# Folding the rarely taken passes of a graph kernel into its hops, reordering two engines in the drain, and pairing the last hop's groups

**Profile.** The page is one execution under the profiler, slowest core; times in us unless marked ns, Lnnn a source line. Parts: engine busy times, 40 slices in busy tenths (PEclk is TensorE's granted clock), DMA queues, the critical chain, the costliest instruction groups (busy, mean ns, idle before and its releaser), DMA issues. The chain is left out here.

```text
span 1885.8 us, 40567 instructions
## 1 busy us (share of the span) xinstructions
PE 1408.1 (75%) x10014; PEld 1282.0 (68%) x10014; DVE 1581.5 (84%) x6059; ACT 1343.1 (71%) x6481; POOL 1134.1 (60%) x1204
## 2 busy tenths in 40 slices
PE   1366888888887737688788878774158898888887
PEld 1256788888887637587777777764146787777776
DVE  5665999999996526589999999898259999999998
ACT  0489899999995336699999989986245565555551
POOL 3577777777740067777777766000477777777750
PEclk8578999999998957799999999998579999999999
DMA  2122333333331221134555545336324556655654
GB/s 57 41 60 75 90 105 107 105 107 107 104 87 51 73 66 54 53 95 113 145 150 143 141 135 146 91 105 181 94 75 131 155 158 161 162 157 154 164 145 130
DMA packets 302424, 211.00 MB, mean 112 GB/s; under 512 B 29448, under 2 KB 283207, under 8 KB 302167
## 3 DMA queue, kind: packets, MB, share of 16 engines
q1 hardware_dynamic: 264248, 130.25, 24.8%
q0 software_dynamic: 37920, 77.74, 15.3%
HBM read 130.62 MB, written 77.25 MB: 110 GB/s over the span
## 5 line engine op out<-in xcount | busy, mean ns | idle before, releaser
L2026 POOL DMA_INDIRECT ec_raw<-x,src_col x391 | 369.9, 946 | 280.9 <-issue 278.8
L1430 POOL DMA_INDIRECT eb_raw<-sums,src_col x391 | 376.5, 963 | 250.4 <-issue 233.7
L1430 POOL DMA_INDIRECT early_raw<-in_x,src_col x383 | 363.7, 950 | 127.3 <-issue 120.3
L2065 PE MATMUL ec_sum_ps<-ec_ring,ec_select 128*128 x1568 | 219.9, 290 | 47.1 <-DVE ec_stage L2215 37.1
L2065 PEld LDWEIGHTS ec_sum_ps<-ec_ring,ec_select 128*128 128x128 f32 x1568 | 196.7, 196 | 83.8 <-issue 77.2
L1482 PE MATMUL eb_sum_ps<-eb_ring,eb_select 128*128 x1568 | 219.4, 291 | 43.6 <-issue 31.3
L1482 PEld LDWEIGHTS eb_sum_ps<-eb_ring,eb_select 128*128 128x128 f32 x1568 | 199.5, 202 | 58.5 <-issue 55.2
L1482 PE MATMUL ea_sum_ps<-ea_ring,ea_select 128*128 x1568 | 208.0, 285 | 15.9 <-DVE ea_select L1832 6.1
L1482 PEld LDWEIGHTS ea_sum_ps<-ea_ring,ea_select 128*128 128x128 f32 x1568 | 194.6, 199 | 21.8 <-issue 20.2
L2099 ACT ACTIVATE ec_turned<-ec_turn_ps 128x512 f32<-128x512 f32 x98 | 58.5, 597 | 193.1 <-PE ec_turn_ps L2042 193.1
L1457 PE MATMUL ea_prod_ps<-w_t,ea_turned 128*128 128x129 f32 x784 | 122.6, 304 | 94.4 <-ACT ea_turned L1528 83.3
(11 more groups left out here) (322 smaller groups left out, 3992.8 us busy)
## 6 DMA issues: line engine op xcount, KB each, us to landing
sums<-ea_stage SPq DMA_DIRECT2D x98, 256.0 KB
x<-eb_stage SPq DMA_DIRECT2D x98, 256.0 KB
ec_stage<-x SPq DMA_DIRECT2D x196, 128.0 KB
eb_x_in<-in_x SPq DMA_DIRECT2D x97, 256.0 KB
out<-ec_stage SPq DMA_DIRECT2D x97, 256.0 KB
early_raw<-in_x,src_col POOLq DMA_INDIRECT x391, 2.4
eb_raw<-sums,src_col POOLq DMA_INDIRECT x391
ec_raw<-x,src_col POOLq DMA_INDIRECT x391
```

Source lines behind the costliest of these rows:

```text
L1430: nc.gpsimd.indirect_dma_start(out=raw[:, at * D:(at + 1) * D], out_offset=None, in_=source, in_offset=bass.IndirectOffsetOnAxis(ap=c.src_ ...
L2026: nc.gpsimd.indirect_dma_start(out=raw[:, at * D:(at + 1) * D], out_offset=None, in_=x2, in_offset=bass.IndirectOffsetOnAxis(ap=c.src_col[ ...
L2065: return pe.matmul(sum_ps[n % 2][:, r * D:(r + 1) * D], select[n % 2][:, 2 * r + j, :], ring[:, bass.ds(where, D)], **flags)
```

**Old kernel.**

| what | value |
|---|---|
| median of 3 runs | 1894.55 us (1888.82 to 1894.82) |
| profiled execution | 1887.48 us, span 1885.8 us |
| busy in the span | PE 75%, DVE 84%, ACT 71%, GpSimd (POOL) 60% |
| last hop, GpSimd gathers (L2026) | x391, 946 ns each |
| last hop, PE sums by destination (L2065) | x1568, 290 ns each |
| last hop, DVE selection (L2196) | x98, 1481 ns each |
| last hop, DVE combining (L2203) | 340 ns each, four a step |
| last hop, DVE statistics (L2181) | 280 ns each, four a step |
| last hop, DVE bias (L2209), addition (L2215) | 672 and 675 ns each |

**Task.**

```python
h = jnp.maximum(_layernorm(x, axis=-1), 0.0)
h = proj(expmap0(h))
for W, b in ((W1, b1), (W2, b2)):              # hgcn_conv, twice
    h = proj(mobius_add(proj(mobius_matvec(W, h)), proj(expmap0(b))))
    msg = edge_weight[:, None] * logmap0(h)[src]
    h = proj(expmap0(jax.ops.segment_sum(msg, dst, num_segments=N)))
    h = proj(expmap0(jax.nn.relu(logmap0(h))))
x = x + h
h = jnp.maximum(_layernorm(x, axis=-1), 0.0)
msg_in = (edge_attr_2[:, :, None] * h[src][:, None, :]).reshape(E, 2 * 128)
return x + jax.ops.segment_sum(msg_in @ W_l1.T + b_l1, dst, num_segments=N)
```

**Change tried.** The general-only blocks are gone: their programs are now functions, called inside the hop's own block in the branch that runs only when the flag is set, where all five engines then meet on a semaphore. In the first two hops, at steps past 98, PE makes the second product before the sums and DVE makes the selection at the start of its step. In the last hop the factor groups are 49 pairs, with four buffers of factors in place of three and eight of turned rows in place of ten. The diff leaves changes of indentation out.

```diff
-def hyper_pass(nc, c, name, layer, source, table, normed):
-    with semaphores(nc, name) as sem, ExitStack() as ctx:
+def node_programs(nc, c, name, new_sem, layer, source, table, normed):
+    with ExitStack() as ctx:
+        def sem(n):
+            return new_sem(f"{name}_{n}")
...
-        with nc.Block() as block:
-            @block.sync
-            @general_only(c)
-            def _(sp):
+        def program_sp(sp):
...
+        return program_sp, program_pool, program_pe, program_dve, program_act
...
 # fused_hop, fast_pe
             if 1 <= step <= NQ:
                 multiply(step - 1)
+            if step > NQ:
+                for p in plan.at(plan.back, step):
+                    multiply_again(p)
             for n in plan.at(plan.seg, step):
                 sum_up(n, numbers.pop(n))
             if step < NQ:
                 turn(step)
-            for p in plan.at(plan.back, step):
-                multiply_again(p)
+            if step <= NQ:
+                for p in plan.at(plan.back, step):
+                    multiply_again(p)
...
 # fused_hop, fast_dve
+            chosen = plan.at(plan.seg, step + 1)
+            if step > NQ:
+                for n in chosen:
+                    choose(n)
+                    meanwhile()
             back = plan.at(plan.back, step - 1)
...
-            for n in plan.at(plan.seg, step + 1):
-                choose(n)
-                meanwhile()
+            if step <= NQ:
+                for n in chosen:
+                    choose(n)
+                    meanwhile()
...
 # last_hop
-    plan = Plan([2, 3] + [4] * 22 + [3, 2], tail=3, last_links=2, after=-1)
-    PARTS, RAWS, TURNS, STAGES = 3, 8, 10, len(stage)
+    plan = Plan([2] * 49, tail=3, last_links=2, after=-1)
+    PARTS, RAWS, TURNS, STAGES = 4, 8, 8, len(stage)
...
 # edge_pass
+        node_sp, node_pool, node_pe, node_dve, node_act = nodes(sem)
+        met = sem("met")
...
+        def general(eng, node_program, slow):
+            node_program(eng)
+            eng.sem_inc(met, 1)
+            eng.wait_ge(met, 5)
+            slow(eng)
...
-        def either(eng, slow, fast):
+        def either(eng, node_program, slow, fast):
             is_slow = eng.value_load(c.slow[0:1, 0:1], min_val=0, max_val=1)
             with eng.If(is_slow > 0):
-                slow(eng)
+                general(eng, node_program, slow)
             with eng.Else():
                 fast(eng)
...
 # build
-            hyper_pass(nc, c, "la", 0, x, table, True)
-            edge_pass(nc, c, "ea", table, dram["dst_rows"], sums, fused=...)
-        hyper_pass(nc, c, "lb", 1, sums, table, False)
-        edge_pass(nc, c, "eb", table, dram["dst_rows"], agg, fused=...)
-        residual_pass(nc, c, "rs", agg, x, x2, wide)
-        edge_pass(nc, c, "ec", wide, dram["dst_rows"], sums, out, x2)
+            edge_pass(nc, c, "ea", ..., lambda sem: node_programs(nc, c, "la", sem, ...), fused=...)
+        edge_pass(nc, c, "eb", ..., lambda sem: node_programs(nc, c, "lb", sem, ...), fused=...)
+        edge_pass(nc, c, "ec", ..., lambda sem: residual_programs(nc, c, "rs", sem, ...), out, x2)
```

More of the change, by code:

```diff
@@ new lines, in program_sp, with load, store, step @@
+        def program_sp(sp):
+            def load(i, par):
+                if not (isinstance(i, int) and i < 2):
+                    sp.wait_ge(turned_ps, GQ * (i - 1))
+                    if normed:
+                        sp.wait_ge(lifted, GQ * (i - 1))
+                    else:
+                        sp.wait_ge(squared, GQ * (i - 1))
+                        sp.wait_ge(squared_too, GQ * (i - 1))
+                if has_tail and isinstance(i, int) and i == NGRP - 1:
+                    first = GT * P * i
+                    whole, some = divmod(N - first, GT)
+                    sp.dma_start(rows[par][whole:whole + 1, 0:some * D], source[first + whole * GT:N, :].rearrange(
+                        "(p t) d -> p (t d)", p=1)).then_inc(tail_loaded, 16)
+                    sp.wait_ge(tail_loaded, 16)
+                    sp.dma_start(rows[par][0:whole, :], source[first:first + whole * GT, :].rearrange(
+                        "(p t) d -> p (t d)", t=GT)).then_inc(loaded[par], 16)
+                else:
+                    sp.dma_start(rows[par][:, :], source[bass.ds(GT * P * i, GT * P), :].rearrange(
+                        "(p t) d -> p (t d)", t=GT)).then_inc(loaded[par], 16)
+            def store(i):
+                sp.wait_ge(finished, GQ * (i + 1))
+                sp.dma_start(table[bass.ds(GT * P * i, GT * P), :].rearrange("(p t) d -> p (t d)", t=GT),
+                             made[:, :]).then_inc(stored, 16)
+            def step(h, par, first=False):
+                load(2 * h + (2 + par), par)
+                if not first:
+                    store(2 * h + par - 1)
+            load(0, 0)
+            load(1, 1)
+            for par in range(2):
+                step(0, par, par == 0)
+            with sp.Fori(1, NGRP // 2 - 2) as h:
+                for par in range(2):
+                    step(h, par)
+            for par in range(2):
+                step(NGRP // 2 - 2, par)
+            for i in range(NGRP - 3, NGRP):
+                store(i)
+            sp.wait_ge(stored, 16 * NGRP)
@@ new lines, in program_pool, with squares, bias_parts, step @@
+        def program_pool(pool):
+            g = nc.gpsimd
+            def squares(h, par):
+                i = 2 * h + par
+                if not normed:
+                    pool.wait_ge(loaded[par], 16 * (h + 1))
+                    at_least(pool, summed, i - 1)
+                for k in range(POOL_SQ):
+                    if normed:
+                        pool.wait_ge(lifted, GQ * i + k + 1)
+                    have = row_sq[par] if normed else rows[par]
+                    g.tensor_tensor(quad(row_sq[par], k), quad(have, k), quad(have, k), ALU.mult).then_inc(
+                        squared, GQ - POOL_SQ + 1 if k == POOL_SQ - 1 else 1)
+            def bias_parts(i, par):
+                pool.wait_ge(factors, i + 1)
+                at_least(pool, finished, GQ * i)
+                for k in range(GQ):
+                    g.tensor_tensor(tiles(quad(bias_part, k)), under(c.bias[layer][:, :], 4), over(cols(be, k), D),
+                                    ALU.mult).then_inc(biased, 1)
+                for k in range(GQ):
+                    pool.wait_ge(scaled, GQ * i + k + 1)
+                    pool.wait_ge(biased, GQ * i + k + 1)
+                    g.tensor_tensor(quad(made, k), quad(made, k), quad(bias_part, k), ALU.add).then_inc(finished, 1)
+            def step(h, par):
+                i = 2 * h + par
+                squares(h, par)
+                if not (isinstance(i, int) and i == 0):
+                    bias_parts(i - 1, 1 - par)
+            for par in range(2):
+                step(0, par)
+            with pool.Fori(1, NGRP // 2) as h:
+                for par in range(2):
+                    step(h, par)
+            bias_parts(NGRP - 1, (NGRP - 1) % 2)
@@ new lines, in program_pe, with turn, multiply, step @@
+        def program_pe(pe):
+            def turn(h, par, k):
+                q = GQ * (2 * h + par) + k
+                if normed:
+                    pe.wait_ge(centred, q + 1)
+                elif k == 0:
+                    pe.wait_ge(loaded[par], 16 * (h + 1))
+                at_least(pe, relued, q - 1)
+                for r in range(4):
+                    last = pe.transpose(turn_ps[(k + par) % 2][:, r * P:(r + 1) * P],
+                                        rows[par][:, (4 * k + r) * D:(4 * k + r + 1) * D], c.ident[:, :])
+                last.then_inc(turned_ps, 1)
+            def multiply(h, par, k):
+                i = 2 * h + par
+                q = GQ * i + k
+                slot = (k + par) % 2
+                pe.wait_ge(relued, q + 1)
+                at_least(pe, copied, q - 1)
+                for r in range(4):
+                    r_t = turned[slot][:, r * P:(r + 1) * P]
+                    last = pe.matmul(prod_ps[slot][:, r // 2, (r % 2) * (D + 1):(r % 2 + 1) * (D + 1)], r_t,
+                                     c.w_t[layer][:, :], start=True, stop=True)
+                last.then_inc(multiplied, 1)
+            def step(h, par):
+                for k in range(GQ):
+                    turn(h, par, k)
+                    if k:
+                        multiply(h, par, k - 1)
+                multiply(h, par, GQ - 1)
+            for par in range(2):
+                step(0, par)
+            with pe.Fori(1, NGRP // 2) as h:
+                for par in range(2):
+                    step(h, par)
@@ new lines, in program_act, with take_turned, lift, square @@
+        def program_act(act):
+            TANH_AT, LOG_AT = 2, GQ - 2
+            def take_turned(h, par, k):
+                q = GQ * (2 * h + par) + k
+                slot = (k + par) % 2
+                act.wait_ge(turned_ps, q + 1)
```

(226 more changed lines are left out.)

772 lines of the change are left out of this document (212 added, 560 removed).

**Forecast.** Bounds: a ring of PE, DVE and ACT in the first drain, ACT in the second, DVE in the last hop. First drain -5, second -1, blocks -8, last hop -3 sum to -17 us: 1878 us, range 1864 to 1892.

**Outcome.** The kernel now needs 1.4% less time.

The kernel took 1862.84 us, the median of four runs (1860.21 to 1866.42), against 1893.1 us for the kernel before. The estimated ratio is 0.9857 with a 95% interval of 0.9841 to 0.9874, that is 27 us less where 17 were forecast; the two medians by themselves lie 30 us apart. The profiled execution took 1862.24 us, its span 1860.5 us against 1885.8.

A forecast was written before the change was run, and what follows sets the result against it.

The forecast's parts named there:

- The reordered drain of the first hop: First hop's drain: product ahead of sums, select ahead of bias saves 0.5 us in some ten steps, -5 us.
- the ring over DVE's select: First hop's drain: PE, DVE and ACT wait for one another, about 4 us a step; opened, about 3.5 us.
- The second hop's drain: Drain of the second hop: ACT is busy nearly throughout, so the reorder brings only -1 us.
- The blocks: Between hops: one block costs an estimated 2.5 us; three go, all on the path, -8 us.
- The pairs: Last hop: 49 chains instead of 26, DVE becomes the bound; 33 - 16 - 20 = -3 us.
- the added operations: Last hop: added chains of 17 small operations, counted at 85 ns each, 1.45 us a chain, +33 us of DVE work.
- idle time: Last hop: DVE's idle time, 18 us in 400, takes about half of the added work, entered as -20 us.
- the shorter lag: Last hop: message lag falls from seven steps to three, moving four steps from the end into the idle start, -16 us.
- The feared way to the slower side: Last hop: each added operation costs DVE 162 ns, 63 us instead of 33, near 1908 us; slower by over 0.3%: 0.09.

**Why the direction was right, which steps held and which missed.**

**The outcome and its main cause.** The change took 27 us off 1893.1. Each part alone, put into the kernel before, gave: reordered drains 11 us (ratio 0.9941), merged blocks 10 us (0.9945), pairs 3 us (0.9985; its interval, 0.9969 to 1.0001, takes in no change at all). Their product is 0.9871, inside the interval of the whole change (0.9841 to 0.9874). So the two reordered drains are the largest part and the three removed blocks nearly as large. Within the drains PE's order is what counts: in the first hop's even steps the evictions follow one another every 3.52 us instead of 3.92, and in its first steps PE's clock dips less (0.95 instead of 0.83). The forecast was 17 us, and the measured median lies 1 us under the low end of the range it gave; the ratio, applied to the 1894.55 us that the forecast started from, gives 1867 us, inside it.

**The reordered drain of the first hop: right pace, wrong ring, mis-sized term.** The forecast was that select, sums, second product, scaling and bias follow one another in a ring, that the new order opens it, and that this brings 0.5 us in some ten steps, 5 us. The whole kernel gained 10 us with PE's product put first alone (the select still last on DVE), 6 us with DVE's select put first alone, and 11 us with both. The evictions of the first drain split these gains, here from the same eviction on in each kernel:

| order | first eight steps (PE busy, clock) | next eight (PE busy, PE idle) | last four |
|---|---|---|---|
| old | 41.2 us (31.6, 0.83) | 31.3 us (24.6, 6.7) | 12.9 us |
| DVE's select first alone | 37.1 us (27.9, 0.95) | 31.2 us (24.6, 6.6) | 12.9 us |
| PE's product first alone | 36.6 us (27.9, 0.95) | 28.2 us (22.9, 5.3) | 13.4 us |
| both | 35.5 us (27.7, 0.95) | 28.1 us (22.9, 5.3) | 14.9 us |

The next eight are the even steps that the forecast looked at, and its pace held: 4 us a step against 3.5 were forecast, 3.92 and 3.52 us measured. But the ring over DVE's select is not what set the pace: with the select made early it stayed at 3.90 us, with PE's order alone it fell to 3.52. The idle stretches ahead of PE's sums are 1.05 to 1.23 us long in the old order whether the profile names the select or "issue", and as long where the select was ready well before. Timeline of the kernel before, where the select ends at 627.55 us:

```profile
626.07 1.48 DVE L1832 TENSOR_TENSOR ea_select<-ea_held_ps,rel 128x1280 f32<-128x1280 f32 x1
627.08 1.06 PE L1467 MATMUL ea_again_ps<-w_t,ea_turned 128*128 128x128 f32 x8
...
629.22 2.21 PE L1482 MATMUL ea_sum_ps<-ea_ring,ea_select 128*128 x16 [1.08 <-issue]
```

With the product first, PE's sums of a step take 1.95 us instead of 2.1 to 2.3, and its idle stretches, now ahead of the product, are 0.8 to 1.0 us. So PE's own sequence sets the even steps. What PE does in those idle stretches, and why they and the sums get shorter, the runs don't show.

The size missed because the first drain gave 6.8 us with the reorder alone and 8.9 us in the whole change (6.7 in the kernel after with a longer chain added in its last hop). The forecast left out the first steps of the drain, where the factors of the last group are still being made and ACT loads a table for its tanh. They brought 5.7 us, the even ones 3.2, and the last four lost 2.0. Of the 5.7 us, 3.9 are PE's busy time for the same matrix products, with the clock at 0.95 instead of 0.83; with DVE's select first alone it is 3.7 of 4.1 us. In one of these steps the old order took 9.4 us from one eviction to the next (587.05 to 596.47 us), the new one 5.95 us. Timeline of the kernel before in that step:

```profile
587.05 0.61 ACT L1577 ACTIVATE ea_stage<-ea_sum_ps 128x512 f32<-128x512 f32 x1
587.68 1.28 ACT L1608 ACT_TABLE_LOAD   x1
...
589.68 1.22 PE L1493 MATMUL ea_sum_ps<-ea_ring,ea_select 128*128 x4 [1.49 <-issue]
590.69 3.19 PE L1482 MATMUL ea_sum_ps<-ea_ring,ea_select 128*128 x14
592.35 0.23 ACT L1608 ACTIVATE ea_th<-ea_arg 128x28 f32<-128x28 f32 x1 [3.39 <-DVEq L1702]
...
593.68 1.74 PE L1467 MATMUL ea_again_ps<-w_t,ea_turned 128*128 128x128 f32 x8
```

The 14 matrix products of the sums take 3.19 us there and 1.73 at full clock, four more that only some steps have 1.22 and 0.71, the second product 1.74 and 1.06: together 2.7 us. PE ran at 1.2 instead of 2.4 GHz, after it had waited 1.7 and 1.5 us just before. With the new order the same sums ran at full clock, behind waits of 0.4 and 0.8 us. Over 590 to 605 us the granted clock was 0.73 with the old order and 1.00 with the new one. The Trainium skill's page "TensorE: Matmul & The Clock Gate", section "What's actually happening", says that the default state is throttled and activity releases it; the trace agrees, with 0.73 against 1.00 in that stretch.

**The second hop's drain: mis-sized.** It was put at 1 us, because ACT is busy nearly throughout. With the reorder alone it gave 4.1 us, with PE's product first alone 5.4 us, in the whole change 2.4 us; kernels with the old order spread from 109.6 to 111.4 us there, so single traces tell it to about 2 us. ACT being busy 81 of 110 us left room that the forecast did not look for.

**The blocks: close, by an average that hid two sizes.** The forecast was 2.5 us each and 8 us in all. With the merge alone the kernel gained 10 us: 2.8 ahead of the first hop, 2.0 before the second, 5.3 before the third. SyncE shows that a block between hops costs 5.1 us, twice the estimate. Only 2.0 us of it show before the second hop, because with the blocks merged DVE and GpSimd reach their fast branch 3.2 and 3.5 us after SyncE. Before the third hop DVE is late too, but there it waits for the first gathered rows anyway.

**The pairs: the net was right by luck, two terms were too large.** The forecast was that DVE becomes the bound in the last hop, that the added operations cost 33 us, that idle time swallows 20 of them, that the shorter lag wins 16 us, and that 3 us are left. It called the 20 us "about half" of 33; with half, 16.5 us, its own sum would have come to nothing. Measured with the pairs alone: 3 us less. DVE was busy 399.82 of 400 us, so the bound was right. In the change itself the drain won 15.1 us (16 forecast) and falling behind the gathers cost 12.7 us (33 less 20, so 13 forecast). But the added work was 24.6 us and not 33, and idle time swallowed some 12 us of it and not 20; the two misses cancelled. DVE filled 26.8 us of idle time in all, 17.8 in the 400 us of the steady stretch and 9.0 in the first 63 us of the hop, but 14.9 us of that took the work that had moved there from the drain. The feared way to the slower side, that each added operation costs its full 162 ns, is refuted: six further operations in each chain, 294 in all, cost 24.9 us, 85 ns each, the figure that the forecast had used without a row for it. The 391 operations that the pairs add show as 63 ns each (24.6 us of busy time). That is a net figure: the pairs also halve the columns of the operations that were there already, and the records of the most frequent ones fall from 159 to 162 ns down to 148 to 153. How much of the difference between 63 and 85 ns this explains was not tested.

**What to carry to other kernels.**

In a drain, reorder one engine at a time and read the pace of the evictions: an engine that the profile names as waited for need not set the pace. Here it named DVE's select for half of PE's idle time in the even steps; making the select earlier left them at 3.90 us, and changing PE's own order brought them to 3.52. Size the gain from the worst steps too (table loads, a dipping clock), not from the even ones alone. An empty block between two stages cost 5.1 us on SyncE, but what removing it brings is read from the engine that the next stage needs first. Spreading small dependent operations more finely trades steady work for a shorter drain, and on an engine with 18 us of slack in 400 that was nearly even.

**What the runs showed of the hardware that was not expected.**

A skipped block with its barriers and its read of the flag costs 5.1 us on SyncE between two hops. When the rarely taken programs stand inside the block of the hop, some engines arrive in their branch about 3 us later than the first: in the kernel after SyncE starts the third hop at 1314.94 us, GpSimd at 1315.70, ACT at 1317.75 and DVE at 1318.49, where before ACT, SyncE and DVE came between 1336.39 and 1336.64 and GpSimd at 1337.51. The cause was not tested. The Trainium skill's page "Runtime: NRT & Kernel Launch", section "Instruction fetch mechanics", says that a taken branch whose target lies outside the fetched pages has to wait for them; the late arrival behind a longer skipped program fits that, and no run here tells it from other causes.

One small DVE operation of 8 columns between larger ones has a record of 150 ns but costs the stream 63 to 88 ns (63 is the net figure of 391 added while others got narrower; 294 added to an otherwise unchanged hop cost 85 ns each in time and 88 in busy time). The sum of DVE's records is more than its busy time, and cost is to be read from the starts that follow one another or from a run with more of them.
